# Bias rows spread by one-row products, sums and bases moved, two transfers merged: a masked attention kernel with residual norm on eight cores

## The chip, the cores and the metric

The kernel runs on the 8 cores of one Trainium2 chip, one program on all of them. The time is device microseconds of the slowest core. An execution's time is somewhat longer than the span between the first and the last instruction of its slowest core: both are given below. Engines are named as the profile names them: PE (TensorE matmul), PEld (its weight load), DVE (VectorE), ACT (ScalarE), POOL (GpSimd), SP (SyncE, which issues the transfers).

## What is computed

Shapes: `x` and `masked_x` are 4096 x 256, `adj` is 4096 x 4096 of booleans, the weights are 256 x 256, the biases have 256 elements.

```python
x_bar = mean(x, axis=0)
lQ, lK, lV = masked_x @ Wlq, x @ Wlk, x @ Wlv + blv
gQ, gK, gV = masked_x @ Wgq, x_bar @ Wgk, x_bar @ Wgv + bgv
es, eV = masked_x @ Wes, masked_x @ Wev + bev
local  = where(adj, lQ @ lK.T / 16, -1e9)
glob   = gQ @ gK.T / 16
m      = max(max(local, 1), glob, es)
le, ge, ee = exp(local - m), exp(glob - m), exp(es - m)
denom  = sum(le, -1) + ge + ee
res    = le / denom @ lV + ge / denom * gV + ee / denom * eV
out    = layernorm(x + maximum(res, masked_x))
```

## The kernel before

Each core owns 512 of the 4096 queries (`QN`, four tiles of 128, `QT`) and goes over all 4096 keys in 32 tiles of 128 (`KT`), two tiles to a group (`NG` = 16 groups). Products of importance are made in three passes from operands split into a high and a low part (`three_passes`, L282); a high part is a copy by ACT, the low part a subtraction by DVE or POOL. The two matrices Wlq and Wlk are first multiplied into one, so that the keys are the raw columns of `x`. Every engine has its order written out by hand and waits on semaphores; SP issues all transfers in one order (L235 to L274).

**Start.** PE runs products on zeros (`keep_busy`, L296; `WARM` = 3 ahead of the first real product). Then it makes the product of the query weights (L304), in two halves of the contraction as the two transfers of `wlq_wlk_T` land (L236), with `BETWEEN` = (2, 4) further products on zeros behind them. A 32-bit product of 128 x 256 stands in the profile as two pieces. ACT makes high parts of `masked_x_T` (L500, two transfers, L238) and of the product (L504); DVE makes the low parts in the order L651, L655 twice, L651, then the first keys' low parts (L663); PE multiplies them into the queries (L290); DVE takes the queries' low parts (L666) and the scores begin (L282, `scores`). SP issues the third block of keys only once L663 is done.

**Scores.** For each of 32 key tiles PE makes six matmuls (L282), DVE copies the unmasked ones into `scores_kept` (L688, L693) and keeps a running maximum in PSUM (L702, for the last two tiles L708). ACT and POOL make the parts of keys and values (L465, L470; L582, L587) as they land.

**Middle.** PE makes the global key (L366) and global value (L369, both in `global_key`), ACT takes them (L533, L534), PE makes the global query (L376), turns the maximum of the last two tiles (`turn_top`, L351, two halves, four transposes each), makes the self values of the first two query tiles (`self_values`), spreads the maximum over partitions (`spread_top`, L357), and makes the last two self values. DVE takes the query's low part (L724), reduces both halves (L712), and takes the larger (L728, `half_tops`, a tiny instruction with two operands in SBUF); `spread_top` waits for it. ACT takes each self value (L487) and then begins the exponentials. POOL adds the rows of x to those of masked_x (L605) behind its last values (L587).

**Weights.** In 18 units (`NU`: four single tiles, then 14 groups) DVE subtracts the maximum (L734, one operand in PSUM), ACT takes the exponential twice (L495, L496), DVE makes the low weights (L739, two operands in SBUF), and PE multiplies them with the values in 12 matmuls a tile (L382, L383, L386). Behind the eighth low weights (`LATER` = 8) POOL makes the bias work: bev and bgv less blv (L609, L610), the sum into the global value (L613), into all self values (L615), and blv into the rows (L617). The biases were brought by SP as rows broadcast to all partitions (L233). DVE adds the global term (`base`, L755) in the last four units, one behind each low weights.

**Tail.** The sums of the first query tile end as soon as the last weights are there; those of the other three follow, and each is scaled, turned, projected (L282 with `wlv`), and normalised; the normalised rows are stored.

## Time and profile before

| | |
|---|---|
| time, median of 2 runs | 130.99 us (130.91 to 131.06) |
| the profiled execution's own time | 130.08 us |
| its span, slowest core (4) | 128.0 us |
| spans of all cores | 125.6 to 128.0 us |
| busy on core 4 | PE 115.4, PEld 102.0, DVE 105.1, ACT 72.8, POOL 56.0 us |
| chain that ended last | DVE 30%, PE 29%, DMA 20%, ACT 7%, issue 5%, POOL 4% |

The chain is the work that ended last, followed back step by step. An average over the span says little here, since the stages have different limits; the stretches in windows and the timelines of single cores say more. The cores run the same program on other data and differ in how early their transfers land and when the clock of TensorE rises.

### The profile page before, as it was taken

How to read it: one execution, taken by the hardware profiler on the slowest of the kernel's cores; microseconds unless marked ns; L12 is line 12 of the kernel's file. 1: busy time of each engine (PE TensorE's matmuls, PEld its weight loads, DVE VectorE, ACT ScalarE, POOL GpSimd, SP SyncE). 2: the span in 40 equal slices, each digit the busy share in tenths (PEclk: the TensorE clock that was granted, in tenths of full speed). 3: DMA queues.
4: the chain of work that ended last, by engine and by line, in shares of the span. 5: the costliest groups of instructions: out<-in, count | busy, mean ns of one | idle time of the engine just before them, and what ended most of it. 6: DMA issues, size and time to landing. Idle time of an engine off the chain costs nothing.

```text
span 128.0 us, 1896 instructions; the slowest of 8 cores (125.6 to 128.0 us)
## 1 busy us (share of the span) xinstructions
PE 115.4 (90%) x702; PEld 102.0 (80%) x702; DVE 105.1 (82%) x131; ACT 72.8 (57%) x119; POOL 56.0 (44%) x40
## 2 busy tenths in 40 slices
PE   6799999999999999999978999999999996799710
PEld 5478688888888888886967999999999995799600
DVE  6808549999999999999666989999999999466691
ACT  4018645898279172073239797986659996244400
POOL 8400087899699976059920000099700000022350
PEclk9999999999999999999999999999999999999995
DMA  2898999768975999798000000000000000000004
GB/s 56 141 291 224 284 283 265 282 174 244 315 252 169 274 259 287 264 311 125 1 0 0 0 5 0 0 0 5 0 0 0 0 5 0 0 0 0 0 3 164
DMA packets 5736, 14.99 MB, mean 117 GB/s; under 512 B 608, under 2 KB 2272, under 8 KB 5728
## 3 DMA queue, kind: packets, MB, share of 16 engines
q1 hardware_dynamic: 5728, 14.88, 41.5%
q8 instruction: 5, 0.08, 0.2%
q14 instruction: 3, 0.02, 0.2%
HBM read 14.35 MB, written 0.52 MB: 116 GB/s over the span
## 4 chain that ended last, share of the span: by engine, by line
DVE 30%; PE 29%; DMA 20%; ACT 7%; issue 5%; POOL 4%; SPq 2%; DVEq 0%
DMA values_staged<-in_x_keys 17%; DVE weights_low L739 14%; DVE scores_kept L734 11%; PE scores_then_sums L282 9%; DMA wlq_wlk_T<-in_wqk 3%; PE scores_then_sums L296 3%; PE scores_then_sums L304 3%; PE scores_then_sums L382 2%; ACT weights_high L495 2%; ACT scores_kept L496 2%; POOL keys_low L582 2%; PE scores_then_sums L386 2%; PE scores_then_sums L383 2%; POOL values_low L587 2%; ACT values_high L470 2%
## 5 line engine op out<-in xcount | busy, mean ns | idle before, releaser
L382 PE MATMUL scores_then_sums<-values_high,weights_high 128*128 128x258 f32 x128 | 32.8, 287 | 2.8 <-DVE weights_low L739 1.8
L383 PE MATMUL scores_then_sums<-values_low,weights_high 128*128 128x256 f32 x128 | 32.2, 281 | 0.0
L382 PEld LDWEIGHTS scores_then_sums<-values_high,weights_high 128*128 128x128 f32 x128 | 24.2, 189 | 3.4 <-ACT weights_high L495 2.3
L739 DVE TENSOR_TENSOR weights_low<-scores_kept,weights_high 128x1024 fp32r<-128x1024 f32 (+1 forms) x18 | 22.8, 1265 | 2.4 <-ACT scores_kept L496 2.3
L383 PEld LDWEIGHTS scores_then_sums<-values_low,weights_high 128*128 128x128 f32 x128 | 24.2, 189 | 0.0
L282 PE MATMUL scores_then_sums<-queries_high,keys_high 128*128 128x512 f32 x62 | 24.1, 389 | 0.0
L282 PE MATMUL scores_then_sums<-queries_high,keys_low 128*128 128x512 f32 x62 | 24.1, 389 | 0.0
L282 PE MATMUL scores_then_sums<-queries_low,keys_high 128*128 128x512 f32 x62 | 24.1, 389 | 0.0
L688 DVE COPY_PREDICATED scores_kept<-mask,scores_then_sums 128x1024 f32<-128x1024 uint8 x15 | 20.0, 1334 | 3.6 <-PE scores_then_sums L282 2.0
L582 POOL TENSOR_TENSOR keys_low<-keys_staged,keys_high 128x1024 fp32r<-128x1024 f32 x7 | 16.9, 2407 | 12.6 <-ACT keys_high L465 12.5
L386 PE MATMUL scores_then_sums<-values_high,weights_low 128*128 128x258 f32 x128 | 21.8, 284 | 0.1
L587 POOL TENSOR_TENSOR values_low<-values_staged,values_high 128x1024 fp32r<-128x1024 f32 x8 | 17.5, 2206 | 8.6 <-ACT values_high L470 8.6
L495 ACT ACTIVATE weights_high<-scores_kept 128x1024 fp32r<-128x1024 f32 (+1 forms) x18 | 17.3, 961 | 7.0 <-DVE scores_kept L734 7.0
L734 DVE TENSOR_TENSOR scores_kept<-scores_kept,spread 128x1024 f32<-128x1024 f32 (+1 forms) x18 | 19.6, 1091 | 0.7 <-PE spread L357 0.7
L702 DVE TENSOR_TENSOR top<-top,scores_kept 128x1024 f32<-128x1024 f32 x15 | 18.5, 1232 | 0.5
L386 PEld LDWEIGHTS scores_then_sums<-values_high,weights_low 128*128 128x128 f32 x128 | 18.0, 189 | 0.5 <-DVE weights_low L739 0.5
L496 ACT ACTIVATE scores_kept<-scores_kept 128x1024 f32<-128x1024 f32 (+1 forms) x18 | 17.1, 949 | 0.0
L470 ACT ACTIVATE values_high<-values_staged 128x1024 fp32r<-128x1024 f32 x8 | 8.4, 1056 | 12.2 <-DMA values_staged<-in_x_keys 12.2
L623 POOL TENSOR_TENSOR self_values<-self_values,keys_staged 128x256 f32<-128x256 f32 x4 | 2.9, 732 | 27.0 <-ACT self_values L568 27.0
L282 PEld LDWEIGHTS scores_then_sums<-queries_high,keys_low 128*128 128x128 f32 x62 | 11.6, 188 | 2.5
L282 PEld LDWEIGHTS scores_then_sums<-queries_low,keys_high 128*128 128x128 f32 x62 | 11.6, 188 | 2.4
L282 PEld LDWEIGHTS scores_then_sums<-queries_high,keys_high 128*128 128x128 f32 x62 | 11.6, 188 | 2.3
(126 smaller groups left out, 148.8 us busy)
## 6 DMA issues: line engine op xcount, KB each, us to landing
keys_staged<-in_xT SPq DMA_DIRECT2D x8, 512.0 KB, 6.5
values_staged<-in_x_keys SPq DMA_DIRECT2D x8, 512.0 KB, 8.2
mask<-in_mask SPq DMA_DIRECT2D x3, 512.0 KB, 5.5
global_weights<-in_wlate SPq DMA_DIRECT2D x1, 768.0 KB, 9.0
wlq_wlk_T<-in_wqk SPq DMA_DIRECT2D x2, 256.0 KB, 4.9
masked_x_T<-in_mxT SPq DMA_DIRECT2D x2, 256.0 KB, 7.2
keys_staged<-in_x_rows SPq DMA_DIRECT2D x1, 512.0 KB, 6.5
keys_staged<-in_mx_rows SPq DMA_DIRECT2D x1, 512.0 KB, 9.6
```

The costliest lines, as they stand in the source:

```text
L282: last = nc.tensor.matmul(to, a(c), b(c), start=(c == 0 and n == 0), stop=(c == DC - 1 and n == 2))
L382: nc.tensor.matmul(o_ps[:, t, 0:VW], high, v_hi[:, p], start=(p == 0), stop=False)
L383: nc.tensor.matmul(o_ps[:, t, 0:D], high, v_lo[:, p], start=False, stop=False)
L386: return nc.tensor.matmul(o_ps[:, t, 0:VW], p_lo[:, p, P * t:P * (t + 1)], v_hi[:, p], start=False, stop=(p == KT - 1))
L495: nc.scalar.activation(high_of(u), kept[:, at], ACT.Exp).then_inc(hi_ready, 1)
L496: nc.scalar.activation(kept[:, at], kept[:, at], ACT.Exp).then_inc(exp_done, 1)
L582: nc.gpsimd.tensor_tensor(k_lo[:, i % KR], k_raw[:, i % 2], k_hi[:, i % KR], ALU.subtract).then_inc(k_lo_done, 1)
L587: nc.gpsimd.tensor_tensor(v_lo[:, at], v_raw[:, at], v_hi[:, at, 0:D], ALU.subtract).then_inc(v_lo_done, 1)
L688: nc.vector.copy_predicated(kept[:, t:t + GT], mask_sb[:, t // MT % 2, t % MT:t % MT + GT], s_ps[:, t % (2 * GT):t % (2 * GT) + GT]).then_ ...
L702: nc.vector.tensor_tensor(top[:], top[:], kept[:, GT * n:GT * (n + 1)], ALU.max).then_inc(top_steps, 1)
L734: nc.vector.tensor_tensor(s, s, spread[:].unsqueeze(1).broadcast_to([P, len(tiles_of(u)), QN]), ALU.subtract).then_inc(shifted, 1)
L739: nc.vector.tensor_tensor(p_lo[:, span_of(u)], kept[:, span_of(u)], high_of(u), ALU.subtract).then_inc(lo_ready, 1)
```

## The change

The biases no longer come broadcast: three rows of 256 are brought by ACT's queue into one partition, and PE spreads each over 128 partitions by a product with a row of ones (contraction 1), behind the product of the query weights. DVE takes them out of PSUM, as blv, and as bev and bgv less blv, ahead of its first low part. Score tiles 0 and 1 wait for that. The two transfers of the query weights become one, so do those of masked_x; all warm-up products stand in front. POOL's sums move from behind the eighth low weights to right behind L605, in the order rows plus blv, global value, self values one by one. The first half of the maximum is turned ahead of the global query, the global value's product moves behind the second half, and only one self value stands ahead of `spread_top`. The four `base` instructions move behind the last low weights. Memory for two more small tiles is found among the late-filled scores, so one more fill of ACT has its waits.

```diff
-WARM = 3
-BETWEEN = (2, 4)
+WARM = 7
@@ sync
-                for c in range(DC):
-                    sp.dma_start(wqk_sb[:, :, c], wqk[:, :, c]).then_inc(wqk_loaded[c], 16)
-                for c in range(DC):
-                    sp.dma_start(m_raw[:, c], mxT[:, c]).then_inc(m_loaded[c], 16)
+                sp.dma_start(wqk_sb[:], wqk).then_inc(wqk_loaded, 16)
+                sp.dma_start(m_raw[:], mxT).then_inc(m_loaded, 16)
...
-                wide(blv[:], blv_in)
-                wide(bgv[:], bgv_in)
-                wide(bev[:], bev_in)
@@ tensor
+                pe.wait_ge(wqk_loaded, 16)
                 for c in range(DC):
-                    pe.wait_ge(wqk_loaded[c], 16)
                     for a in range(DC):
                         product = nc.tensor.matmul(mm_ps[:, a], wqk_sb[:, 0, c, P * a:P * (a + 1)], wqk_sb[:, 1, c],
                                                    start=(c == 0), stop=(c == DC - 1))
...
-                    keep_busy(BETWEEN[c])
+                pe.wait_ge(ones_row_made, 1)
+                pe.wait_ge(bias_loaded, 48)
+                for n, to in enumerate((blv_ps, bias_ps[:, 0], bias_ps[:, 1])):
+                    nc.tensor.matmul(to, ones_row[0:1], bias_rows[0:1, n], start=True, stop=True).then_inc(bias_spread, 1)
...
+                    if t < GT:
+                        pe.wait_ge(bias_taken if t else blv_taken, 1)
...
-                    for c in range(DC):
-                        last = nc.tensor.matmul(key_ps[:, 16:16 + D], x_wide[:, c], wgv[:, c], start=(c == 0), stop=(c == DC - 1))
                     last.then_inc(g_made, 1)
...
+                def global_value():
+                    for c in range(DC):
+                        last = nc.tensor.matmul(value_ps, x_wide[:, c], wgv[:, c], start=(c == 0), stop=(c == DC - 1))
+                    last.then_inc(g_val_ready, 1)
...
                 global_key()
+                turn_top(0)
                 global_query()
-                turn_top(0)
                 turn_top(1)
+                global_value()
                 self_values(0)
-                self_values(1)
                 spread_top()
-                self_values(2)
-                self_values(3)
+                for t in range(1, QT):
+                    self_values(t)
@@ scalar
+                for n, row in enumerate((blv_in, bev_in, bgv_in)):
+                    act.dma_start(bias_rows[0:1, n], row.rearrange("(a n) -> a n", a=1)).then_inc(bias_loaded, 16)
                 load(0)
@@ gpsimd
+                nc.gpsimd.memset(ones_row[:], 1.0).then_inc(ones_row_made, 1)
...
                 nc.gpsimd.tensor_tensor(rows_sb[:, 1], rows_sb[:, 1], rows_sb[:, 0], ALU.add).then_inc(rows_moved, 1)
-
-                pool.wait_ge(lo_ready, LATER)
-                pool.wait_ge(bias_loaded, 48)
-                nc.gpsimd.tensor_tensor(bev[:], bev[:], blv[:], ALU.subtract).then_inc(bias_moved, 1)
-                nc.gpsimd.tensor_tensor(bgv[:], bgv[:], blv[:], ALU.subtract).then_inc(bias_moved, 1)
-                pool.wait_ge(bias_moved, 2)
-                pool.wait_ge(g_val_taken, 1)
-                nc.gpsimd.tensor_tensor(g_val[:], g_val[:], bgv[:], ALU.add).then_inc(g_val_made, 1)
-                pool.wait_ge(e_taken, QT)
-                nc.gpsimd.tensor_tensor(e_val[:, :, ES:EW], e_val[:, :, ES:EW], bev[:].unsqueeze(1).broadcast_to([P, QT, D]), ALU.add).then_inc(e_done, 1)
+                pool.wait_ge(blv_taken, 1)
                 pool.wait_ge(rows_moved, 1)
                 nc.gpsimd.tensor_tensor(rows_sb[:, 0], rows_sb[:, 0], blv[:].unsqueeze(1).broadcast_to([P, QT, D]),
                                         ALU.add).then_inc(rows_moved, 1)
+                pool.wait_ge(bias_taken, 1)
+                pool.wait_ge(g_val_taken, 1)
+                nc.gpsimd.tensor_tensor(g_val[:], g_val[:], bgv, ALU.add).then_inc(g_val_made, 1)
+                for t in range(QT):
+                    pool.wait_ge(e_taken, t + 1)
+                    nc.gpsimd.tensor_tensor(e_val[:, t, ES:EW], e_val[:, t, ES:EW], bev, ALU.add).then_inc(e_done, 1)
@@ vector
+                dve.wait_ge(bias_spread, 1)
+                nc.vector.tensor_copy(blv[:], blv_ps).then_inc(blv_taken, 1)
+                dve.wait_ge(blv_taken, 1)
+                dve.wait_ge(bias_spread, 3)
+                nc.vector.tensor_tensor(bias[:], bias_ps, blv[:].unsqueeze(1).broadcast_to([P, 2, D]), ALU.subtract).then_inc(bias_taken, 1)
...
+                reduce_half(0)
                 dve.wait_ge(query_hi_done, 1)
                 nc.vector.scalar_tensor_tensor(query_lo, query_ps[:, 0:DC].unsqueeze(2), SCALE, query_hi, ALU.mult, ALU.subtract).then_inc(query_lo_done, 1)
-                reduce_half(0)
                 reduce_half(1)
...
-                    if u >= NU - QT:
-                        base(u - NU + QT)
+                for t in range(QT):
+                    base(t)
```

## Rows read from the trace of the kernel before

**Rows 1.** The view of cores: span and mean granted clock.

```profile
core 4: 128.0 us, clock 0.990
core 5: 125.6 us, clock 0.992
```

**Rows 2.** Timeline of core 4, scores and weights: start us, us, engine, line, operation.

```profile
67.84 0.39 PE L382 MATMUL scores_then_sums<-values_high,weights_high 128*128 128x258 f32 x1 [0.99 <-ACT weights_high L495]
```

**Rows 3.** Windows of core 4 in the weights: length, busy per engine (count), PEclk, DMA.

```profile
92.00:104.00 12.00, 12.00 (x102) 12.00 (x102) 12.00 (x13) 10.63 (x14) 0.02 (x1) 1.00 0.00 1
```

**Rows 4.** Timeline of core 4, the last two units of weights.

```profile
103.30 0.47 DVE L755 SCALAR_TENSOR_TENSOR self_values<-global_values,ocal_self_global_factors,self_values 128x256 f32<-128x256 f32 x1
...
103.69 1.21 DVE L739 TENSOR_TENSOR weights_low<-scores_kept,weights_high 128x1024 fp32r<-128x1024 f32 x1
...
109.51 0.19 PEld L382 LDWEIGHTS scores_then_sums<-values_high,weights_high 128*128 128x128 f32 x1 [1.06 <-issue]
```

**Rows 5.** Timeline of DVE on core 4, 83 to 93 us.

```profile
86.92 2.79 DVE L739 TENSOR_TENSOR weights_low<-scores_kept,weights_high 128x1024 fp32r<-128x1024 f32 x1
...
90.77 2.33 DVE L739 TENSOR_TENSOR weights_low<-scores_kept,weights_high 128x1024 fp32r<-128x1024 f32 x1
```

**Rows 6.** Timeline of POOL on core 4, 84 to 93 us.

```profile
86.42 2.21 POOL L615 TENSOR_TENSOR self_values<-self_values,bev 128x1024 f32<-128x1024 f32 x1
88.59 3.42 POOL L617 TENSOR_TENSOR keys_staged<-keys_staged,blv 128x1024 f32<-128x1024 f32 x1
```

**Rows 7.** Timeline of core 4, the start.

```profile
1.19 2.93 PE L296 MATMUL scores_then_sums<-zeros 128*128 128x256 f32 x6 [1.19 <-DVE zeros L642]
...
4.81 2.07 PE L304 MATMUL scores_then_sums<-wlq_wlk_T 128*128 128x256 f32 x4 [0.69 <-DMA wlq_wlk_T<-in_wqk]
...
8.38 1.53 PE L304 MATMUL scores_then_sums<-wlq_wlk_T 128*128 128x256 f32 x4
...
9.75 1.89 PE L296 MATMUL scores_then_sums<-zeros 128*128 128x256 f32 x8
...
9.91 0.69 DVE L651 TENSOR_TENSOR masked_x_low<-masked_x_T,masked_x_high 128x512 fp32r<-128x512 f32 x1 [3.28 <-ACT masked_x_high L500]
...
15.10 0.69 DVE L666 TENSOR_TENSOR queries_low<-spread,queries_high 128x512 fp32r<-128x512 f32 x1 [0.71 <-ACT queries_high L513]
```

**Rows 8.** Timeline of core 5, the start.

```profile
8.66 0.69 DVE L651 TENSOR_TENSOR masked_x_low<-masked_x_T,masked_x_high 128x512 fp32r<-128x512 f32 x1 [2.04 <-ACT masked_x_high L500]
```

**Rows 9.** DMA issues: tile, queue, count, KB, median us from issue to landing.

```profile
wlq_wlk_T<-in_wqk SPq DMA_DIRECT2D x2, 256.0 KB, 4.9
...
bev<-in_bev SPq DMA_DIRECT2D x1, 128.0 KB, 7.4
```

**Rows 10.** Timeline of core 5, the middle.

```profile
56.98 0.95 PE L366 MATMUL scores_then_sums<-x_wide,global_weights 128*128 128x1 f32 x8
...
58.02 2.37 POOL L605 TENSOR_TENSOR keys_staged<-keys_staged 128x1024 f32<-128x1024 f32 x1
...
59.10 0.69 DVE L708 TENSOR_TENSOR last_top<-top,scores_kept 128x512 f32<-128x512 f32 x1
...
61.35 0.68 DVE L712 TENSOR_REDUCE half_tops<-spread 128x4 f32<-128x512 f32 x1
...
62.06 0.17 DVE L728 TENSOR_TENSOR local_self_global_tops<-half_tops 128x4 f32<-128x4 f32 x1
...
62.41 0.60 PE L357 MATMUL spread<-eye,local_self_global_tops 128*128 128x128 f32 x4
...
65.43 0.39 PE L382 MATMUL scores_then_sums<-values_high,weights_high 128*128 128x258 f32 x1 [0.99 <-ACT weights_high L495]
```

**Rows 11.** Timeline of core 4, the middle.

```profile
62.30 2.40 POOL L605 TENSOR_TENSOR keys_staged<-keys_staged 128x1024 f32<-128x1024 f32 x1
...
63.87 0.85 DVE L728 TENSOR_TENSOR local_self_global_tops<-half_tops 128x4 f32<-128x4 f32 x1
```

**Rows 12.** Windows of core 1, the middle.

```profile
62.00:66.00 4.00, 4.00 (x28) 4.00 (x27) 1.93 (x4) 1.12 (x3) 0.00 (x0) 0.73 0.00 0
```

More of the change, by code:

```diff
@@ L30 @@
 TAIL = 6
-LATER = 8
 MT = 8
@@ L74, in build @@
             z_lo = sb("sums_low", [P, QT, DC, P], F32R, early)
-            sb("gap", [P, (NG - 3) * GW - DC * EW - DC * D - QT * VW - 2 * QT * D], FP32, early)
+            sb("gap", [P, (NG - 2) * GW - 32 - DC * EW - DC * D - 3 * D - P - QT * VW - 2 * QT * D], FP32, early)
             wev = sb("wev", [P, DC, EW], FP32, early)
             wlv = sb("wlv", [P, DC, D], FP32, early)
+            bias_rows = sb("bias_rows", [P, 3, D], FP32, early)
+            ones_row = sb("ones_row", [P, P], FP32, early)
             wqk_sb = sb("wlq_wlk_T", [P, 2, DC, D], FP32, early)
@@ L116, in build @@
         blv = sb("blv", [P, D], FP32)
-        bgv = sb("bgv", [P, D], FP32)
-        bev = sb("bev", [P, D], FP32)
+        bias = sb("bev_and_bgv_less_blv", [P, 2, D], FP32)
+        bev, bgv = bias[:, 0], bias[:, 1]
         one = sb("one", [P, 2], FP32)
@@ L146, in build @@
         mm_ps = s_ps[:, 2:2 + DC, 0:D]
+        bias_ps, blv_ps = s_ps[:, 1].rearrange("p (a d) -> p a d", d=D), s_ps[:, 0, D:2 * D]
         q_ps = (across, spread)
-        key_ps, query_ps = s_ps[:, 1], s_ps[:, 0]
+        key_ps, query_ps, value_ps = s_ps[:, 1], s_ps[:, 0], s_ps[:, 1, 0:D]
         turned_top = (across, spread)
@@ L365, in global_key @@
                         for c in range(DC):
-                            nc.tensor.matmul(key_ps[:, j:j + 1], wgk[:, c, P * j:P * (j + 1)], x_wide[:, c, 0:1],
-                                             start=(c == 0), stop=(c == DC - 1))
-                    for c in range(DC):
-                        last = nc.tensor.matmul(key_ps[:, 16:16 + D], x_wide[:, c], wgv[:, c], start=(c == 0), stop=(c == DC - 1))
+                            last = nc.tensor.matmul(key_ps[:, j:j + 1], wgk[:, c, P * j:P * (j + 1)], x_wide[:, c, 0:1],
+                                                    start=(c == 0), stop=(c == DC - 1))
                     last.then_inc(g_made, 1)
@@ L476, in fill @@
                         act.wait_ge(mm_lo_done, DC)
+                        act.wait_ge(bias_spread, 3)
                         act.wait_ge(q_made, DC)
@@ L533, in _ @@
                 nc.scalar.activation(g_key[:], key_ps[:, 0:DC], ACT.Copy).then_inc(g_taken, 1)
-                nc.scalar.activation(g_val[:], key_ps[:, 16:16 + D], ACT.Copy).then_inc(g_val_taken, 1)
                 act.wait_ge(g_made, 2)
@@ L537, in _ @@
                 nc.scalar.activation(query_hi, query_ps[:, 0:DC].unsqueeze(2), ACT.Copy, scale=SCALE).then_inc(query_hi_done, 1)
+                act.wait_ge(g_val_ready, 1)
+                nc.scalar.activation(g_val[:], value_ps, ACT.Copy).then_inc(g_val_taken, 1)
                 for t in range(QT):
```

16 lines of the change are left out of this document (7 added, 9 removed).

## The prediction

> **What bounds the kernel now.** I read the view of cores first, then the chain of waits on the slowest core, then windows and timelines of each stage, on that core and on a quick one. The slowest core takes 128.0 us and a quick one 125.6 [rows 1]. On core 4 the first matmul with weights starts at 67.84 [rows 2], on core 5 at 65.43 [rows 10]: from there to the end both take 60.2 us. So the cores differ only ahead of the weights, and the change has three places: start, middle, weights. Scores lie between the first two; PE makes them without a pause, and I leave them at their length.
>
> In the weights PE is full: 102 matmuls in 12.00 us are 0.118 us each [rows 3]. It runs dry only twice, ahead of each of the last two units, about 1.0 us each time; the second stands in [rows 4]. The last low weights come late because of an earlier loss. DVE needs 1.21 us for a low-weights instruction [rows 4], but two of them took 2.79 and 2.33 [rows 5]. The first of these ends at 89.71, 1.1 after POOL's L615 (86.42 to 88.63); the second ends at 93.10, 1.1 after L617 (88.59 to 92.01), which itself took 3.42, having had to wait for the first [rows 5, 6]. The two engines take turns here and don't overlap. The subtractions of L734 ran beside POOL unharmed; they have only one operand in SBUF.
>
> The Trainium skill says the same on its page "SBUF — State Buffer", section "SBUF: two separate sides": a VectorE operation with two SBUF inputs and a GpSimd operation that reads SBUF exclude each other for a whole instruction. By that rule the work that is moved would block whatever two-operand instruction of DVE stands in its new place; this is taken up as a rival below.
>
> **Weights: -2.0 us.** The change takes POOL's sums out of this stretch. That gives DVE back 1.58 + 1.12 = 2.7 us [rows 4, 5]. It also takes three bases of 0.47 us from in front of the last low weights [rows 4], net about 0.4 each since instructions overlap slightly. DVE's last low weights then need no longer than about 3 us less than before, and PE can use only what it idled: 2 x 1.0 = 2.0 us. The bases themselves run while PE still works on the last units; without that cover they would cost 4 x 0.47 = 1.9 us. Bounds: 0, if ACT keeps the last units late anyway, and -2.1. I take -2.0, because PE reaches the last unit 39.7 us after its first matmul (109.51 - 67.84 - 2.0), and DVE, freed of 2.7 + 1.2 us, gets there at about 38.
>
> **Start: +0.2 us on core 4, more on the quick cores.** Before, PE warms up from 1.19 in six pieces taking 2.93, waits 0.69, makes half of the product at 4.81 in 2.07, further zeros, and the other half by 9.91 (8.38 + 1.53) [rows 7]. These pieces go at 0.47 to 0.49 us, the lower level of the clock (1.2 GHz); the eight pieces at 9.75 take 1.89, or 0.22 to 0.24 each, the upper level (2.4 GHz) [rows 7]. After: 14 warm-up pieces without a pause. Entirely at the lower pace they end at 1.19 + 14 x 0.47 = 7.8; if the clock rises after six, at 4.1 + 8 x 0.22 = 5.9. I take 6.8. The joined transfer must have landed by then. Each half took 4.9 us in the median [rows 9]; with one issue of 0.74 the whole should be in between 4.5 and 7. The product is 8 pieces: 6.8 + 1.7 = 8.5, where it was 9.91: -1.4.
>
> What follows is new on the path. The three one-row products are six pieces of 256 columns. A contraction of one row can cost nothing less in columns, so I bound them by 0 (if the low parts waited for something else) and 6 x 0.47 = 2.8, and take the full pace: 6 x 0.22 = 1.3. DVE then subtracts 2 x 256 columns out of PSUM, 0.69 like L666 [rows 7]; the copy of blv fits before it. With a handover of 0.1 that is +2.1 before DVE can begin its low parts. They are on the path because DVE is one queue: behind the two bias instructions stand both low parts of masked_x and of the product, the first keys' low parts (for which SP's third block of keys waits), and both low parts of the queries. From L651 to the end of L666 it was 9.91 to 15.79 [rows 7]; 0.5 us of that were waits for parts that now come earlier. Sum for core 4: -1.4 + 2.1 - 0.5 = +0.2. On core 5 L651 started at 8.66 [rows 8], and now at about 10.6 or later: +1.9. The quick cores lose their lead and the cores draw together. Should the warm-up run at the lower pace throughout, 1.0 is added everywhere. The bias rows leave on ACT's queue in the first microseconds; the slowest broadcast row took 7.4 us [rows 9], so even at that they would be in at about 9, some 0.5 late. Smaller, they should be in long before. SP's two fewer issues and the absent broadcast rows are worth nothing: DMA work ahead of them in the queue is the same, and PE sets the length of the scores.
>
> **Middle: +0.7 us on core 4, +0.2 to +1.7 on the others.** Take core 5 and count from L366 at 56.98. The second half of the maximum is ready at 59.79, that is 2.8 [rows 10]. DVE then reduces the first half (0.69), takes the query's low part, and reduces the second (0.68), and asks for L728 at 4.4, where it was 5.1 [rows 10]. On PE the same products are done in another order: its waits are now for the first half of the maximum (0.7 us idle) where it waited for the global key (0.5). It can spread the maximum at 4.9 where it was 5.4 (62.41 - 56.98). But ACT's exponentials wait for the last self value, and behind `spread_top` there are now three self values instead of two, 6 x 0.118 = 0.7 more. Net: 0.2 later, not earlier, though the maximum is known sooner.
>
> Now POOL. L605 runs 58.02 to 60.39 on core 5 [rows 10], or 1.0 to 3.4, and the sum with blv now follows at once for as long again, 3.4 to 5.8. L728 has both operands in SBUF and is asked for in this time. That such a tiny instruction waits is seen on core 4: it took 0.85 us instead of 0.17 and ended at 64.72, L605 at 64.70 [rows 11]. So on core 5 spread_top goes from 4.9 to 5.9, with three self values queued behind it: +1.2 in all. On core 4 L605 itself is the one that holds L728, as before, and the extra self value adds 0.7. Bounds: +0.2 with no overlap, +2.4 for a whole sum met at its start plus 0.2, less the part where PE wasn't ready; I keep +0.2 to +1.9. Where POOL is late, as on core 4, its single self-value sums also meet the first low weights: about 0.3 us.
>
> **The sum.** Core 4: 128.0 + 0.2 + 0.7 + 0.3 - 2.0 = 127.2. Core 5: 125.6 + 1.9 + 1.2 - 2.0 = 126.7. Others between, and one at +1.7 in the middle near 127.3. So the slowest core comes from 128.0 to about 127.2: -0.8. The profiled execution took 130.08, 0.91 below the median of 130.99; taking 0.8 from the median gives 130.2.
>
> **The rivals.**
> - *Everything hides.* The warm-up meets an early clock, L728 slips in ahead of the sum with blv on all cores: start -0.2, middle +0.2, weights -2.0: 129.0. For it: rows show POOL's L605 at other places on each core. Against: eight cores must all be lucky.
> - *Slower: L728 waits for POOL's sum.* If the slowest core meets the sum with blv at its beginning (+1.9) and the start costs +1.0 there, it is +0.9: 131.9. It decides once the wait of L728 and the later start together exceed 2.0 us. By the rule of the Trainium skill named above (the page "SBUF — State Buffer") this is what happens wherever the two meet; the trace agrees on core 4. A fall of the clock adds to it: core 1 stood at a mean of 0.73 from 62 to 66 [rows 12], after a stretch of one-column products and waits such as both kernels have; a longer wait for L728 makes it likelier.
> - *The tail doesn't gain.* DVE and ACT are late for the last two units anyway: weights 0, so +1.2: 132.2. Against: DVE's own lengths leave it over 1 us.
> - *The product isn't sooner.* The joined transfer lands at 8 instead of below 7: start +1.4 on core 4, 131.4; it is included in the upper part of the range.
>
> **The numbers.** Forecast 0.55 (129.4 to 131.0 for itself), everything hides 0.17, slower 0.20, tail without gain 0.04, late transfer 0.04. The low end, 128.8, is the first rival with the -2.1 of the weights and 0.1 more in the start; the high end, 132.0, is the second. Two per cent, about what a measurement can tell from no change, is 2.6 us: 128.4 and 133.6. Faster than that 0.07 (part of the first rival), slower 0.03, within 0.90.
>
> **What the next profile would show.** L739 at 1.21 us throughout and no idle PE before the last two units; L651 at 10.4 to 11.2 on all cores; the sum with blv right behind L605, and L728 ending with one of the two on most cores; from L366 to the first matmul with weights 8.7 to 10.2 us (8.45 on core 5), and from there to the end 58.2. Wrong would be the forecast if L651 started before 9.5, or if the last low weights still came late.

## The result: slower by half a per cent

| | before | after |
|---|---|---|
| time, median | 130.85 us (129.61 to 141.07, 37 runs) | 131.15 us (130.62 to 142.97, 38 runs) |
| ratio after to before | | 1.0046, 95% interval 1.003 to 1.0062 |
| the profiled execution's own time | 130.08 us | 132.31 us |
| its span, slowest core (4) | 128.0 us | 130.3 us |
| spans of all cores | 125.6 to 128.0 us | 127.4 to 130.3 us |

Forecast were 130.2 us and a gain of 0.6%; it is a loss of 0.5%. The time lies in the range, the sign was wrong. The profiled execution of after is 1.2 us over its median, so core 4 below is a bad case of it; means over the eight cores are given beside. The upper ends of both ranges are runs in which a die's clock was low, and the ratio leaves them out.

The view of cores of after answers to [rows 1]: core 4 lost 2.3 us and core 5, a quick one, 2.5. The granted clock, a mean over the span, had been 0.99 on both before the change; it is lower on both now.

```profile
core 4: 130.3 us, clock 0.948
core 5: 128.1 us, clock 0.960
```

I cut every core's span at three instructions: the end of the last low part of the queries (end of the start), the first global-key product, and the first matmul with weights. Read from the timelines of all eight cores (us, mean; core 4 in brackets):

| | before | after | difference |
|---|---|---|---|
| start | 15.0 (15.8) | 17.7 (19.3) | +2.7 (+3.5) |
| scores | 42.6 (42.9) | 42.6 (42.6) | 0 |
| middle | 9.0 (9.2) | 10.0 (10.5) | +1.0 (+1.3) |
| weights and tail, to the end | 60.2 (60.2) | 58.2 (58.0) | -2.0 (-2.1) |

The weights gave what was forecast. The start ate that and more, and the middle took another microsecond.

**Start of after, core 4.** Timelines of PE and then of DVE (start us, us, engine, line, operation, and in brackets the idle time before it and what ended it); they answer to [rows 7].

```profile
1.19 4.74 PE L289 MATMUL scores_then_sums<-zeros 128*128 128x256 f32 x14 [1.19 <-DVE zeros L647]
5.77 1.89 PE L297 MATMUL scores_then_sums<-wlq_wlk_T 128*128 128x256 f32 x8
9.72 1.66 PE L306 MATMUL scores_then_sums<-bias_rows,ones_row 1*128 1x256 f32 x6 [2.06 <-DMA bias_rows<-in_bgv]
11.31 0.80 PE L283 MATMUL across<-masked_x_high,wlq_wlk_product_high 128*128 128x512 f32 x1
12.84 0.80 PE L283 MATMUL across<-masked_x_low,wlq_wlk_product_high 128*128 128x512 f32 x1 [0.73 <-DVE masked_x_low L662]
13.43 0.63 PE L283 MATMUL across<-masked_x_high,wlq_wlk_product_low 128*128 128x512 f32 x1
13.86 0.63 PE L283 MATMUL across<-masked_x_high,wlq_wlk_product_high 128*128 128x512 f32 x1
...
17.27 0.63 PE L283 MATMUL spread<-masked_x_high,wlq_wlk_product_low 128*128 128x512 f32 x1
```

```profile
10.42 0.42 DVE L655 COPY blv<-scores_then_sums 128x256 f32<-128x256 f32 x1 [3.79 <-PE scores_then_sums L306]
11.49 0.69 DVE L658 TENSOR_TENSOR bev_and_bgv_less_blv<-scores_then_sums,blv 128x512 f32<-128x512 f32 x1 [0.65 <-PE scores_then_sums L306]
12.10 0.68 DVE L662 TENSOR_TENSOR masked_x_low<-masked_x_T,masked_x_high 128x512 fp32r<-128x512 f32 x1
...
18.57 0.69 DVE L677 TENSOR_TENSOR queries_low<-spread,queries_high 128x512 fp32r<-128x512 f32 x1 [1.87 <-ACT queries_high L519]
```

Three things are to be seen. The product of the query weights ended at 7.66, 2.2 sooner than [rows 7]. Then PE stood for 2.06, since the third bias row landed only at 9.7: issued at 1.51, it took 8.2 us for 1 KB. Only core 1 waited for it too, 0.31; the others didn't. And the twelve query products follow each other at 0.43 us instead of 0.23 at the upper level. The windows of the same core show why (length, busy per engine (count), PEclk, DMA): the granted clock is at 0.50, 1.2 GHz, from 11.0 to 17.8 us, where core 4 of before had 1.00 from 8 to 18; two windows of before stand below those of after.

```profile
10.00:12.00 2.00, 2.00 (x7) 1.03 (x5) 0.93 (x2) 2.00 (x7) 0.00 (x0) 0.75 0.75 233
12.00:14.00 2.00, 1.27 (x4) 0.88 (x3) 2.00 (x6) 0.33 (x2) 0.00 (x0) 0.50 1.02 405
14.00:16.00 2.00, 2.00 (x7) 1.51 (x6) 1.25 (x3) 0.60 (x1) 0.00 (x0) 0.50 0.31 119
16.00:18.00 2.00, 2.00 (x7) 1.57 (x6) 0.69 (x1) 0.06 (x1) 0.00 (x0) 0.55 0.45 33
```

```profile
12.00:14.00 2.00, 2.00 (x10) 1.63 (x9) 1.52 (x3) 1.09 (x3) 0.00 (x0) 1.00 1.00 372
14.00:16.00 2.00, 1.90 (x8) 1.02 (x7) 1.08 (x2) 1.53 (x4) 0.00 (x0) 1.00 1.03 220
```

Every one of the eight cores has such a fall between 10 and 18 us. In all of them PE had stood idle before it: core 4 for the row, the others around the first query product, waiting for DVE's first low part. On six of them this wait is 1.02 or 1.03 us, with another of up to 0.2 behind it on five; on core 6 PE waited 0.48 for ACT's high part and 0.48 for DVE's low part.

**Middle of after, core 4**, timeline; it answers to [rows 11].

```profile
63.06 2.36 POOL L613 TENSOR_TENSOR keys_staged<-keys_staged 128x1024 f32<-128x1024 f32 x1
...
65.57 2.35 POOL L616 TENSOR_TENSOR keys_staged<-keys_staged,blv 128x1024 f32<-128x1024 f32 x1
...
66.11 1.84 DVE L739 TENSOR_TENSOR local_self_global_tops<-half_tops 128x4 f32<-128x4 f32 x1
...
68.00 1.12 PE L357 MATMUL spread<-eye,local_self_global_tops 128*128 128x128 f32 x4
```

```profile
66.00:68.00 2.00, 1.97 (x8) 1.53 (x6) 1.91 (x2) 0.39 (x1) 2.00 (x2) 0.50 0.00 0
```

The tiny maximum, L739 (L728 before), is asked for 0.5 us after POOL's sum with blv began and ends 0.03 us after it. It took between 0.20 and 2.15 us on the eight cores. Here too the clock stood at 0.50, as the window of 66 to 68 us of this core shows; six cores of after have the fall in the middle, two of before ([rows 12] is one).

**Weights of after, core 4.** Windows, answering to [rows 3], then the low weights of the last two units, answering to [rows 4]: no wait of PE ahead of the last units is left, and a low-weights instruction of 1024 columns never took more than 1.23 us, on any core ([rows 5]: 2.79 and 2.33). The first window of 104 to 108 is after's, the second is before's: PE was busy for 3.12 of 4 us there.

```profile
92.00:104.00 12.00, 12.00 (x103) 12.00 (x102) 12.00 (x13) 11.48 (x15) 0.00 (x0) 1.00 0.01 1
104.00:108.00 4.00, 4.00 (x36) 4.00 (x35) 4.00 (x4) 3.81 (x5) 0.00 (x0) 1.00 0.02 4
```

```profile
104.00:108.00 4.00, 3.12 (x26) 2.94 (x25) 3.96 (x5) 3.44 (x4) 0.00 (x0) 1.00 0.00 0
```

```profile
72.27 0.39 PE L385 MATMUL scores_then_sums<-values_high,weights_high 128*128 128x258 f32 x1 [0.99 <-ACT weights_high L499]
...
106.99 1.22 DVE L750 TENSOR_TENSOR weights_low<-scores_kept,weights_high 128x1024 fp32r<-128x1024 f32 x1
...
109.19 1.23 DVE L750 TENSOR_TENSOR weights_low<-scores_kept,weights_high 128x1024 fp32r<-128x1024 f32 x1 [0.98 <-ACT scores_kept L500]
110.33 1.67 DVE L766 SCALAR_TENSOR_TENSOR self_values<-global_values,ocal_self_global_factors,self_values 128x256 f32<-128x256 f32 x4
```

### The profile page after: what moved, and what is told of

It is laid out like the page before. It is cut to its first block, busy times and chain, and to the rows that moved or that the text cites. A ratio compares the mean times of both kernels' runs of the same rounds, so it can differ in the third digit from the quotient of the medians.

```text
span 130.3 us, 1906 instructions; the slowest of 8 cores (127.4 to 130.3 us)
## 1 busy us (share of the span) xinstructions
PE 117.4 (90%) x704; PEld 104.0 (80%) x704; DVE 104.0 (80%) x133; ACT 72.6 (56%) x119; POOL 53.2 (41%) x42
## 4 chain that ended last, share of the span: by engine, by line
PE 75%; DVE 10%; DMA 6%; ACT 3%; issue 2%; ACTq 1%; DVEq 0%
PE scores_then_sums L275 33%; PE scores_then_sums L389 11%; PE scores_then_sums L385 10%; PE scores_then_sums L386 9%; DMA bias_rows<-in_bgv 6%; DVE weights_low L750 3%; PE spread L283 2%; PE across L283 2%; DVE scores_kept L745 2%; PE scores_then_sums L283 1%; PE scores_then_sums L306 1%; ACT weights_high L499 1%; ACT scores_kept L500 1%; PE top L275 1%; DVE scores_kept L699 1%
## 5 line engine op out<-in xcount | busy, mean ns | idle before, releaser
L750 DVE TENSOR_TENSOR weights_low<-scores_kept,weights_high 128x1024 fp32r<-128x1024 f32 (+1 forms) x18 | 19.8, 1101 | 3.9 <-ACT scores_kept L500 3.8
L594 POOL TENSOR_TENSOR values_low<-values_staged,values_high 128x1024 fp32r<-128x1024 f32 x8 | 17.5, 2202 | 6.7 <-ACT values_high L473 6.7
L499 ACT ACTIVATE weights_high<-scores_kept 128x1024 fp32r<-128x1024 f32 (+1 forms) x18 | 17.3, 963 | 3.6 <-DVE scores_kept L745 3.6
```

The costliest lines, as they stand in the source:

```text
L499: nc.scalar.activation(high_of(u), kept[:, at], ACT.Exp).then_inc(hi_ready, 1)
L594: nc.gpsimd.tensor_tensor(v_lo[:, at], v_raw[:, at], v_hi[:, at, 0:D], ALU.subtract).then_inc(v_lo_done, 1)
L750: nc.vector.tensor_tensor(p_lo[:, span_of(u)], kept[:, span_of(u)], high_of(u), ALU.subtract).then_inc(lo_ready, 1)
```

## The experiments

They ran in three sets, e1 to e4, e5 to e8, e9 to e12, each with its own runs of before beside it (medians 130.23, 130.28 and 130.14 us, where the runs beside after had 130.85); each ratio is to those. Since these medians differ by half a per cent, ratios from different sets are compared with that in mind. "Start" is the mean end of the last low part of the queries, "middle" and "weights" as in the table above.

| | ratio to before | start | middle | weights |
|---|---|---|---|---|
| before (its first profile) | 1 | 15.0 | 9.0 | 60.2 |
| after | 1.0046 (1.003 to 1.0062) | 17.7 | 10.0 | 58.2 |
| e1 weights only | 0.9895 (0.9852 to 0.9939) | 14.7 | 9.6 | 58.2 |
| e2 start only | 1.020 (1.0071 to 1.0329) | 17.7 | 9.2 | 60.1 |
| e3 joined transfers only | 0.9969 (0.9917 to 1.002) | 14.2 | 8.5 | 60.4 |
| e4 middle only | 1.0114 (0.9978 to 1.0249) | 14.9 | 8.9 | 60.2 |
| e5 joined transfers, weights, sums split | 0.9784 (0.9715 to 0.9854) | 14.1 | 8.7 | 58.4 |
| e6 after, sum waits | 1.0069 (1.0031 to 1.0107) | 17.5 | 9.5 | 58.1 |
| e7 after, no late row | 1.0102 (1.0071 to 1.0134) | 17.6 | 10.2 | 58.2 |
| e8 after, DVE's order | 0.9889 (0.9846 to 0.9932) | 14.6 | 9.7 | 58.3 |
| e9 after, zeros | 1.0003 (0.9967 to 1.0038) | 16.2 | 9.6 | 58.2 |
| e10 sums only | 0.9851 (0.9786 to 0.9916) | 14.7 | 9.6 | 58.2 |
| e11 bases only | 0.9898 (0.9842 to 0.9955) | 14.7 | 8.9 | 59.8 |
| e12 as e5, sums not split | 0.9819 (0.9756 to 0.9881) | 14.2 | 9.5 | 58.2 |

**e1_weights_only.** Before, with POOL's sums behind L605, the sum into the self values made one query tile at a time, and the bases last.

```diff
-pool.wait_ge(lo_ready, LATER)
 pool.wait_ge(bias_loaded, 48)
+pool.wait_ge(rows_moved, 1)
+nc.gpsimd.tensor_tensor(rows_sb[:, 0], rows_sb[:, 0], blv[:].unsqueeze(1).broadcast_to([P, QT, D]), ALU.add) ...
 nc.gpsimd.tensor_tensor(bev[:], bev[:], blv[:], ALU.subtract) ...
...
-nc.gpsimd.tensor_tensor(rows_sb[:, 0], rows_sb[:, 0], blv[:].unsqueeze(1).broadcast_to([P, QT, D]), ALU.add) ...
...
-    if u >= NU - QT:
-        base(u - NU + QT)
+for t in range(QT):
+    base(t)
```

> The kernel before with the part on the weights alone: POOL's sums (and its two bias subtractions, with the biases still brought broadcast) right behind L605, and the four bases behind the last low weights. Theory A (the weights part pays, the start part eats it): from the first matmul with weights to the end 58.0 us on every core instead of 60.2, the start as before (L651 at 8.7 to 9.9), the middle longer by 0 to 1.5 us where POOL's sum with blv holds the tiny maximum; time about 129.3, 1.2% less than before. Rival B (the collision of that maximum with POOL is what eats the gain): the middle grows by 2 us or more on the slowest cores and the time is within 0.3% of before.

Weights 2.0 us shorter in the mean, at least 1.4 on each core. The middle pays part of it: L728 took 0.58 to 2.00 us on seven cores, because POOL's second sum holds it. On core 3 (timeline):

```profile
61.51 2.35 POOL L609 TENSOR_TENSOR keys_staged<-keys_staged,blv 128x1024 f32<-128x1024 f32 x1
...
61.89 2.00 DVE L728 TENSOR_TENSOR local_self_global_tops<-half_tops 128x4 f32<-128x4 f32 x1
```

The two end 0.03 us apart. The Trainium skill's page "SBUF — State Buffer", section "SBUF: two separate sides", says that a VectorE operation with two SBUF inputs and a GpSimd operation that reads SBUF exclude each other for a whole instruction; these rows agree, 2.00 us for an instruction that takes 0.17 by itself.

**e2_start_only.** After, with the sums, the bases and the middle as in before.

```diff
-pool.wait_ge(blv_taken, 1)
+pool.wait_ge(lo_ready, LATER)
...
-turn_top(0)
 global_query()
+turn_top(0)
...
-for t in range(QT):
-    base(t)
+    if u >= NU - QT:
+        base(u - NU + QT)
```

> The kernel before with the start part alone: transfers merged, WARM = 7, the biases spread by one-row products and taken by DVE ahead of its low parts; POOL's sums, the bases and the order of the middle as before. Theory A: the start is 2.0 to 3.0 us longer (the end of the last low part of the queries at 16.4 to 19.3 instead of 14.3 to 16.0, the granted clock at 0.5 for 3.4 us somewhere between 11 and 17), the rest as before; time about 133, +1.8%. Rival C (the cores only draw together, the slowest loses nothing): time within 0.4% of before, as forecast for core 4.

The start is after's, 17.7, and the clock stands low on all eight cores somewhere between 11 and 17.3 us, as theory A has it. Of the 2.9 us that the mean core's span is longer than before's first profile, 2.7 are the start. The other 0.3 is the middle, where the clock fell on four cores.

**e3_merge_only.** Before, with each pair of transfers joined and all seven warm-up products ahead.

```diff
-WARM = 3
-BETWEEN = (2, 4)
+WARM = 7
...
+sp.dma_start(wqk_sb[:], wqk).then_inc(wqk_loaded, 16)
+sp.dma_start(m_raw[:], mxT).then_inc(m_loaded, 16)
```

> The kernel before with the two pairs of transfers merged and all warm-up products in front (WARM = 7), and nothing else: biases still brought broadcast by SP. Theory A (the bias rows and DVE's two bias instructions are the cost of the start): no wait of PE behind the product, no fall of the clock before 17 us, L651 when ACT has the first high part, start within 0.5 us of before or up to 1 us shorter; time 130.0 to 130.9. Rival D (the merged transfer or the warm-up in one piece is the cost, since PE then idles ahead of its first query products): the clock falls between 11 and 17 us here too and the time is 1 us or more above before.

The start is 0.8 us shorter, the time hardly changes. So what was bad in e2 isn't the joined transfers; it is the biases. The zeros behind the product are gone here too, and on core 4 PE waited 0.89 and 0.20 us without a fall of the clock; only core 0, with 1.22 and 0.19, had one.

**e4_middle_only.** Before, with the order of PE and DVE in the middle as in after.

```diff
+turn_top(0)
 global_query()
-turn_top(0)
 turn_top(1)
+global_value()
 self_values(0)
-self_values(1)
 spread_top()
```

> The kernel before with the new order of the middle alone: first half of the maximum turned ahead of the global query, global value behind the second half, one self value instead of two ahead of the spreading. Theory A: from the first product of the global key to the first matmul with weights 0.2 us more on cores whose clock stays (8.45 to 8.65), and the clock falls on more cores than the two of before (a middle of 10 to 10.4 there); time +0.3 to +1.0 us. Rival E (the order is harmless; the long middles of the changed kernel are due to POOL's sum): 8.5 to 8.7 on nearly all cores, time within 0.2% of before.

8.70 us on seven cores where before has 8.45, so +0.25 as both theories have it; the eighth, with a fall of the clock, 10.32. The further falls that theory A expected didn't come: one core had one, two had it before. The ratio itself decides nothing.

**e5_merge_weights_split.** Before with e3's transfers and the bases last. POOL's sums are split: the small ones wait for the maximum (`top_found`), the sum into the rows waits for the eighth low weights.

```diff
+pool.wait_ge(top_found, 1)
 pool.wait_ge(bias_loaded, 48)
 nc.gpsimd.tensor_tensor(bev[:], bev[:], blv[:], ALU.subtract)
...
+pool.wait_ge(lo_ready, LATER)
 pool.wait_ge(rows_moved, 1)
```

> A version meant to beat both: the kernel before with the merged transfers and WARM = 7, the bases last, and POOL's sums moved, but not against the tiny maximum of the middle: POOL waits for that maximum, makes its small sums (two bias subtractions, global value, four self values), and adds blv to the rows only behind the eighth low weights. Biases broadcast by SP as before, order of the middle as before. Theory A: middle 8.45 us on cores whose clock stays (it was 8.8 to 10.2 with the sum right behind L605), first matmul with weights to the end 56.2 to 57.0 in the timelines where the changed kernel has 56.0 and before 58.2, start as with the transfers merged; time 1.6% to 2.2% below before. Rival G (POOL's small sums now hold the first low weights and PE starves there): from the first matmul with weights to the end 57.5 or more, time less than 1.3% below before.

The fastest: 127.12 us, within what theory A forecast. (Its 56.0 and 58.2 count the weights to an end some 2 us earlier than the table does.) The middle is 8.45 to 8.57 on seven cores. On core 4 the maximum is out before POOL goes on:

```profile
58.27 2.36 POOL L600 TENSOR_TENSOR keys_staged<-keys_staged 128x1024 f32<-128x1024 f32 x1
...
62.13 0.17 DVE L725 TENSOR_TENSOR local_self_global_tops<-half_tops 128x4 f32<-128x4 f32 x1
...
62.38 0.73 POOL L604 TENSOR_TENSOR bev<-bev,blv 128x256 f32<-128x256 f32 x1 [1.74 <-DVE local_self_global_tops L725]
```

**e6_after_sum_waits.** After, with the sum with blv waiting for the maximum.

```diff
+pool.wait_ge(top_found, 1)
 pool.wait_ge(blv_taken, 1)
```

> The changed kernel with one more wait: POOL's sums behind L605 wait until the tiny maximum of the middle is found. Theory A (that maximum waits for POOL's sum, and three self values stand behind it on PE): the maximum takes 0.17 us on nearly all cores again, the middle is 0.3 to 1.0 us shorter on cores that met the sum, time about 0.5 us below the changed kernel, so within 0.3% of before. Rival E (PE's clock and order set the middle, the maximum's wait is covered): middle unchanged at 8.7 and 10.3, time as the changed kernel, 0.3% to 0.6% above before.

The wait is gone (0.17 us on all cores) and the ratio is not better: 1.0069 against 1.0046, with intervals that overlap. So the gain that theory A forecast wasn't seen. The middle falls to 8.69 to 8.71 on four cores and stays at 10.32 to 10.35 on four, those where the clock fell; the slowest core is one of the latter. Next to e7, of the same set and with the wait, the median span of the slowest core is 0.3 us shorter (128.75 and 129.05). So the lock is at most a small part of the loss.

**e7_after_no_bias_wait.** After, with the three rows that PE spreads filled with a constant by POOL instead of waiting for the transfer; the biases are therefore left out of the result.

```diff
+nc.gpsimd.memset(bias_rows[0:1], 0.01).then_inc(ones_row_made, 1)
-pe.wait_ge(bias_loaded, 48)
+pe.wait_ge(ones_row_made, 2)
```

> The changed kernel, but PE spreads rows that GpSimd filled with a constant, while the three bias rows still come by ACT's queue into a partition that nobody uses: the biases are left out of the result, and no engine of the start waits for their transfer. Theory A (the late row costs 0.3 to 2 us, and the rest of the start's loss is DVE's order and the clock): the wait of PE behind the product is gone, L651's successor starts 0.3 to 0.6 us sooner on most cores and 2 us on the one that waited longest; clock still falls between 11 and 17; time 0.4 to 1.0 us below the changed kernel. Rival F (the late row is the main cost, since the wait is what makes the clock fall): the clock stays up, start 2 us shorter or more on all cores, time 129 or less.

PE no longer waits for a transfer, and the start is 17.6 all the same. The time isn't lower than after's either (1.0102), where both theories had it lower. Windows of core 4:

```profile
12.00:14.00 2.00, 1.79 (x6) 1.22 (x5) 1.64 (x3) 0.25 (x1) 0.00 (x0) 0.56 0.92 350
14.00:16.00 2.00, 2.00 (x7) 1.57 (x6) 0.69 (x1) 0.35 (x1) 0.00 (x0) 0.58 0.61 202
```

The late row costs core 4 of that one profile 2 us; it isn't the loss of the others.

Core 5 of this run is a comparison by luck. PE waited there 1.03 and then 0.20 us in the same places, DVE's first low part began at 11.39, later than on any other core, and the clock stayed at 1.00. The start ended at 16.88, sooner than on the seven others. From the first low part it took 5.5 us, where the seven cores with a fall took 6.7 to 7.0. Core 5 of e6 is a second such case (5.5).

```profile
12.13 0.51 PE L283 MATMUL across<-masked_x_low,wlq_wlk_product_high 128*128 128x512 f32 x1 [1.03 <-DVE masked_x_low L663]
```

```profile
14.00:16.00 2.00, 2.00 (x10) 1.46 (x8) 1.23 (x2) 1.05 (x2) 0.00 (x0) 1.00 0.00 0
```

**e8_after_dve_order.** After, with DVE's two bias instructions moved behind the low parts of masked_x and of the product, nothing else.

```diff
-dve.wait_ge(bias_spread, 1)
-nc.vector.tensor_copy(blv[:], blv_ps).then_inc(blv_taken, 1)
...
 load_low(0)
 product_low(0)
 product_low(1)
 load_low(1)
+dve.wait_ge(bias_spread, 1)
+nc.vector.tensor_copy(blv[:], blv_ps).then_inc(blv_taken, 1)
...
```

> The changed kernel with DVE's two bias instructions moved behind its low parts of masked_x and of the product, ahead of the first keys' low parts. Theory A (those two instructions, and the wait for all three bias rows in front of them, hold up PE's query products): the first low part of masked_x starts when ACT has the high part, at 7 to 9 us instead of 9.8 to 12.1; PE has no wait inside the query products; clock does not fall or falls on few cores; start 1.0 to 2.0 us shorter; time 129.5 to 130.3. Rival H (PE's own queue holds them: the one-row products stand ahead of the query products): start less than 0.6 us shorter.

Start 14.6, three microseconds sooner than after and slightly sooner than before, though the one-row products and both bias instructions are all still there. That is more than theory A's 1.0 to 2.0, and the time, 1.1% below before, is under its 129.5. Timeline of DVE and windows of core 4:

```profile
9.08 0.69 DVE L657 TENSOR_TENSOR masked_x_low<-masked_x_T,masked_x_high 128x512 fp32r<-128x512 f32 x1 [2.45 <-ACT masked_x_high L504]
...
10.96 0.42 DVE L668 COPY blv<-scores_then_sums 128x256 f32<-128x256 f32 x1
11.41 0.69 DVE L671 TENSOR_TENSOR bev_and_bgv_less_blv<-scores_then_sums,blv 128x512 f32<-128x512 f32 x1
...
13.92 0.69 DVE L677 TENSOR_TENSOR queries_low<-spread,queries_high 128x512 fp32r<-128x512 f32 x1
```

```profile
10.00:12.00 2.00, 2.00 (x10) 1.45 (x9) 1.97 (x5) 1.45 (x6) 0.00 (x0) 1.00 0.97 293
12.00:14.00 2.00, 1.76 (x9) 1.10 (x7) 1.97 (x5) 1.19 (x3) 0.00 (x0) 1.00 0.96 378
```

The clock stays at 1.00 on all eight cores. What remained open was how much of the three microseconds is DVE's later low parts and how much the clock.

**e9_after_zeros.** After, with four products on zeros between the one-row products and the query products; DVE's order is after's.

```diff
+for n in range(4):
+    nc.tensor.matmul(q_ps[1][:, 0:D], zeros[:, 0:P], zeros[:], start=True, stop=True)
```

> The kernel after, with four products on zeros (eight pieces, 8 x 0.22 = 1.8 us at the upper level) between the one-row products and the products of the queries, written to PSUM that is not in use yet. Theory A: what loses the last 1 us of the start is that PE stands idle inside the first query product, waiting for DVE's low parts, and its clock then falls to 1.2 GHz. With zeros in this gap the clock stays up (granted 1.00 from 10 to 17 us on most cores), the query products go at 0.23 us spacing, and the last low part of the queries ends about 1 us sooner than after (mean of the cores 16.7 instead of 17.7): about 130.1 us. Theory B: the clock falls for another reason, the one-row products themselves or chance: it falls here too, the start is up to 1 us later than after, about 131.5 us or more.

DVE is as late as in after (its first low part begins at 10.7 in the mean, 10.8 there), but PE has no gap and the clock holds, on all eight cores. So the one-row products by themselves don't bring the fall (theory B); e8, where they stand too, says the same. Core 4, timeline and windows:

```profile
10.36 1.99 PE L308 MATMUL spread<-zeros 128*128 128x256 f32 x8
12.00 0.58 PE L283 MATMUL across<-masked_x_high,wlq_wlk_product_high 128*128 128x512 f32 x1
12.43 0.41 PE L283 MATMUL across<-masked_x_low,wlq_wlk_product_high 128*128 128x512 f32 x1
12.67 0.39 PE L283 MATMUL across<-masked_x_high,wlq_wlk_product_low 128*128 128x512 f32 x1
```

```profile
12.00:14.00 2.00, 2.00 (x10) 1.45 (x9) 2.00 (x5) 0.08 (x1) 0.00 (x0) 1.00 0.82 317
14.00:16.00 2.00, 1.98 (x9) 1.27 (x7) 1.05 (x3) 1.21 (x3) 0.00 (x0) 1.00 0.00 0
```

Eight useless pieces make the start 1.4 us shorter. From DVE's first low part to the end of the start it takes 5.5 us here (16.2 - 10.7), 6.8 in after (17.7 - 10.8). The spans confirm it: the slowest core takes 127.6 us in the median of this kernel's runs, 129.1 in those of after. The time itself came down by less (1.0003 against 1.0046, about 0.6 us), since 2.7 us lie outside the slowest span instead of 2.0; why is open.

**e10_sums_only** and **e11_bases_only.** Before, with one of e1's two moves each.

```diff
@@ e10
-pool.wait_ge(lo_ready, LATER)
...
@@ e11
-    if u >= NU - QT:
-        base(u - NU + QT)
+for t in range(QT):
+    base(t)
```

> The kernel before, with POOL's bias sums alone moved from behind the eighth low weights to right behind the addition of the rows, in after's order; the bases stay in front of the last low weights. Theory A (the two long low weights, 2.7 us of waiting of DVE for POOL, cause both gaps of PE): from the first matmul with weights to the end 2.0 us less, as with both moves. Theory B (the three bases in front, 1.2 us, cause them): 0 to 1 us less.

> The kernel before, with the four base instructions alone moved behind the last low weights; POOL's bias sums stay where they were and hold two low weights. Theory A (the sums alone are enough, the bases give back 1.2 of DVE's delay): from the first matmul with weights to the end 1.0 to 1.2 us less. Theory B (the bases are the cause): 2.0 us less.

The sums alone bring the weights to 58.2, the whole gain. The bases alone bring 0.4 us, less than either theory. Timeline of core 4 in e11: most of what DVE gains turns into a wait for ACT ahead of its last low weights, 0.98 us where it waited 0.21 before, and PE keeps one long gap.

```profile
106.70 0.19 PEld L382 LDWEIGHTS scores_then_sums<-values_high,weights_high 128*128 128x128 f32 x1 [0.32 <-ACT weights_high L495]
107.56 1.22 DVE L739 TENSOR_TENSOR weights_low<-scores_kept,weights_high 128x1024 fp32r<-128x1024 f32 x1 [0.98 <-ACT scores_kept L496]
...
108.91 0.19 PEld L382 LDWEIGHTS scores_then_sums<-values_high,weights_high 128*128 128x128 f32 x1 [1.43 <-issue]
```

**e12_merge_weights.** As e5, with the sums right behind the addition of the rows, as in e1.

```diff
-pool.wait_ge(top_found, 1)
...
-pool.wait_ge(lo_ready, LATER)
```

> The kernel before with the two joined transfers, the bases moved, and the sums right behind the addition of the rows, as in after, where the fastest kernel so far had the small sums behind the maximum and the sum of the rows behind the eighth low weights. Theory A (the tiny maximum instruction waits for POOL's sum and the spread of the maximum with it): 0.17 us for it becomes up to 2 us, the middle 8.8 to 10.3 us where that kernel had 8.46 on seven cores, the time about 1 us more, 128.1. Theory B (what DVE waits for here is hidden by PE's other work): the same time within 0.3 us, 127.2.

On core 3 the maximum took 2.19 us:

```profile
61.94 2.36 POOL L604 TENSOR_TENSOR keys_staged<-keys_staged,blv 128x1024 f32<-128x1024 f32 x1
...
62.13 2.19 DVE L723 TENSOR_TENSOR local_self_global_tops<-half_tops 128x4 f32<-128x4 f32 x1
```

The middle is 9.5 in the mean against 8.7 for e5, so the lock does lengthen it by 0.8, as theory A has it. Without the cores whose clock fell there (0 and 5 here, 7 in e5) it is 9.35 against 8.48. The ratios, 0.9819 and 0.9784, overlap, and 127.67 lies between the two theories: what this is worth in time isn't settled.

## Why the prediction was wrong

**Weights, -2.0: right**, -2.0 in the mean and -2.1 on core 4. The cause too: e10 shows that POOL's sums alone account for it. A third low-weights instruction had been held as well (1.56 us on core 4 of before), which the working didn't count. That three bases count for another 1.2 us of DVE was of no use: one of them stood in a wait for ACT already, and ACT is next behind DVE (e11).

**Start, +0.2 on core 4 and +1.9 on core 5: this step failed.** Measured were +3.5 and +3.0 (14.3 to 17.3). Term by term:
- The product of the query weights, forecast at -1.4 on core 4, came 2.2 sooner there. In the mean of the cores, though, it ended only 0.2 sooner (8.3, was 8.5): core 4 was the latest of before, and the gain read off it wasn't there to be had on the others.
- From the end of the product to DVE's first low part +2.1 was forecast. Core 4 took 4.4: the one-row products took 1.66 (forecast 1.3), and a row landed 2.06 us too late, where the working had at worst 0.5. On the other cores the first low part began at 9.8 to 11.8, where 10.4 to 11.2 was forecast; in the mean it is +1.6 over before.
- From there to the end of the queries' low parts the working took 5.88 - 0.5 = 5.4. Measured were 7.2 on core 4 and 6.8 in the mean, +1.1 over before. This is the term that was missed everywhere. The working let PE wait for DVE and took the products behind the wait at the full clock, without a reason. It did not ask what PE's clock does during the wait: e9 fills the same wait and gets 5.5, and so do the two cores whose clock held by luck (core 5 of e6 and of e7). Before, the eight pieces on zeros at 9.75 in [rows 7] stood in this very place; the change moved them ahead, and the working counted only what that does to the warm-up.

Neither of the two signs by which the forecast would have shown itself wrong came: L651 didn't start before 9.5, and the last low weights weren't late. They watched when the low parts begin, and not how fast PE goes behind them.

So of the 2.7 us lost, 1.6 are DVE's low parts standing behind two bias instructions that themselves wait for PE, and 1.1 are the clock falling in the gap that this makes (1.3 against e9). e8 takes both away with one change of order. That such a gap can lower the clock stood in [rows 12] for the middle; I used it for a rival there and not for the start.

**Middle, +0.7 on core 4, up to +1.7 elsewhere: right in kind.** +1.3 and +1.0 in the mean. The order alone costs 0.25 (e4, forecast 0.2), and L728's wait was seen wherever the sum met it. By itself it costs what the bounds had: core 7 of e9 has no fall of the clock, a wait of 2.33 us and a middle of 10.46. What the forecast left out of its sum is the clock: it fell on six cores instead of two, and a fall is worth 1.6 us here (8.70 and 10.32 in e6). The two don't add up: with both, the middle is 10.3 to 10.6 in after.

**Low weights behind POOL's small sums, +0.3 on core 4:** nothing there, the four low weights of the single tiles took 0.69 each as before. Core 1 met one, 1.20 instead of 0.69, and core 3 lost 0.2.

**The sum.** -0.8 was forecast for the slowest core: 0.2 + 0.7 + 0.3 - 2.0. With what the eight cores measured it is 2.7 + 1.0 - 2.0 = +1.7 for the mean core. The slowest lost less: its median span is 129.1 in the runs of after, 127.8 to 128.1 in the runs of before beside the experiments. The cores did draw together as the forecast said: the slowest stands 0.8 over the mean of the eight in the median of after, 1.0 to 1.6 in those of before. The time lost less again, 0.5%; the spans of the runs of before that this ratio rests on are not on record, so that last step stays open.

**The rival** that ended on this side, L728's wait together with a later start, had the right sign for partly the wrong reason: the wait that it named was there, but taking it away (e6) didn't lower the ratio. The forecast also had a longer wait for L728 make the fall of the clock likelier. The counts hardly bear that out: among the kernels whose start kept the clock (but for one core of e3), it fell in the middle on 9 of 40 cores where the sum with blv stands right behind L605 and can hold L728 (e1, e8, e9, e10, e12), and on 6 of 40 where it doesn't (before, e3, e4, e5, e11). In the kernels where the clock had fallen in the start (after, e2, e6, e7), it fell again in the middle on 19 of 32. Why is open, and so is what makes it fall in the middle of one core and not of another, in programs whose middle is nearly the same.

## What to carry to other kernels

A new producer ahead of a chain should be queued on each engine behind what the chain needs first, even when its result is wanted soon: here the same two instructions cost three microseconds in front of four low parts, and next to nothing behind them (the start of e8 is 0.4 us later than that of e3, which has neither them nor the one-row products). When a change lets PE wait in a stretch where it ran through, price it twice, once as it stands and once with the products behind it at half the clock; with the gap of after it came to that on 30 of 32 cores (after, e2, e6, e7), and useless products in the gap prevented it on all eight (e9). And a large GpSimd sum can be kept off a tiny VectorE instruction with two SBUF operands by letting it wait for that instruction; that shortened the middle by 0.8 us between e12 and e5, and what it is worth in time was not settled here.

## What was not expected of the hardware

- The clock, just risen to 1.00, fell to 0.50 again on waits as short as two of 0.48 us (core 6 of after), while waits of 0.89 and 0.20 (core 4 of e3), of 1.37 and 0.20 (core 2 of e5), and the very waits of after, 1.03 and 0.20 (core 5 of e6 and of e7), passed without one. So the length of the wait alone doesn't draw the line; what does is open. The fall outlasted the wait: most of the twelve query products behind it ran at half pace, with PE busy. Products on zeros in the gap avoided it on all eight cores.
- A row of 1 KB on ACT's queue, issued at 1.51 us, landed at 9.7 on core 4, while transfers of 512 KB from SP's queue were under way; before, broadcast rows of 128 KB took 7.4 [rows 9]. Small did not mean early.
- The joined transfer of 512 KB landed 4.8 us after its issue; each half of 256 KB had taken 4.9 [rows 9]. That is its row in the view of DMA issues of after:

```profile
wlq_wlk_T<-in_wqk SPq DMA_DIRECT2D x1, 512.0 KB, 4.8
```
